# A decoder layer's tail: eight row scalings of ScalarE moved behind the gelus, the row store split 12 and 4, and the W2 load behind it

### What does this kernel compute?

```python
x = _layernorm(x + attention(x, Wq, Wk, Wv, Wo, bo, proj))            # (32, 56, 128), 16 heads of 8, random features
x = _layernorm(x + cross_attention(x, ctx_1024, w_sim, b_sim, W_qv, b_qv))   # ctx (32, 1500, 128)
x = _layernorm(x + experts_ffn(x, ...))

# experts_ffn: a router picks 2 of 8 experts for each row
h = layernorm(x @ Wr1 + br1) * ln_scale + ln_bias
probs = softmax(gelu(h) @ Wr2 + br2)
top_k_probs, top_k_indices = top_k(probs, 2)      # then normed to a sum of 1
for e in range(8):
    x1, x2 = split(x @ W1[e] + b1[e])             # W1[e] (128, 1024)
    output += ((x1 * gelu(x2)) @ W2[e] + b2[e]) * expert_mask[:, :, e]    # W2[e] (512, 128)
```

### What was edited?

The store of rows is split 12 and 4 instead of 8 and 8; the first store waits for the third group of rows instead of the second; W2 is loaded behind it in the queue, and only when all pairs are done. On ScalarE the scaling of groups 2 and 3 moves from between the deviations to behind the last gelu, so that all eight rows of groups 2 to 4 are scaled there.

```diff
-            sp.wait_ge(d_rows_normed, 2)
-            store_rows(0, 8)
-            sp.wait_ge(b_values, PAIRS - 2)
+            sp.wait_ge(d_rows_normed, 3)
+            store_rows(0, 12)
+            sp.wait_ge(b_values, PAIRS)
             for e in range(E):
                 sp.dma_start(w2s[:, e], a["L0_ffn_W2"][e].rearrange("(f p) n -> p f n", p=P)).then_inc(w2_loaded, 16)
             sp.wait_ge(d_rows_normed, len(FINISHED))
-            store_rows(8, PAIRS)
+            store_rows(12, PAIRS)
             sp.wait_ge(r_gates, 1)
...
             hidden_deviations(3)
-            x2_rows(2)
-            x2_rows(3)
             row_deviations(4)
             hidden_deviations(4)
             gelu(2, 1, 4, 6)
             gelu(3, 5, 6, 7)
             gelu(4, 6, 7, 8)
-            x2_rows(4)
+            for n in (2, 3, 4):
+                x2_rows(n)
             act.wait_ge(r_difference, 1)
             act.activation(pw[:, 1], pw[:, 0], ACT.Exp).then_inc(r_exp, 1)
```

### What did one profiled run look like?

How to read it: one execution, slowest core, us unless ns; L and a number is a source line. 1 busy time by engine, 2 the same in 40 slices (tenths; PEclk the granted TensorE clock), 3 DMA queues, 4 the chain that set the end, 5 groups by cost and what they waited for, 6 DMA issues and landing times.

```text
span 437.7 us, 10594 instructions
## 1 busy us (share of the span) xinstructions
PE 382.3 (87%) x3317; PEld 312.2 (71%) x3318; DVE 304.2 (70%) x1004; ACT 254.5 (58%) x653; POOL 134.4 (31%) x204
## 2 busy tenths in 40 slices
PE   8999999989999999999999999921399999999900
PEld 4556666676688888888888887810399999999800
DVE  3899999856765555765576556659457777777725
ACT  3555556645555454885588547663167776666605
POOL 5333321110011111111111101106737777777310
PEclk9999999999999999999999999955589999999965
DMA  5999750000445454545455806022111111112042
GB/s 126 209 247 223 244 213 1 0 1 3 114 108 149 127 139 119 145 111 144 124 140 143 220 8 193 0 70 27 25 34 36 52 49 40 49 44 51 25 145 107
DMA packets 31059, 43.86 MB, mean 100 GB/s; under 512 B 12290, under 2 KB 23685, under 8 KB 31012
## 3 DMA queue, kind: packets, MB, share of 16 engines
q1 hardware_dynamic: 28628, 38.92, 34.1%
q0 software_dynamic: 2240, 4.28, 3.9%
q10 hardware_dynamic: 144, 0.07, 0.1%
HBM read 38.41 MB, written 5.16 MB: 100 GB/s over the span
## 4 chain that ended last, share of the span: by engine, by line
PE 75%; DVE 12%; issue 3%; ACT 3%; POOL 3%; DMA 2%; SPq 0%; DVEq 0%; ACTq 0%; POOLq 0%
PE PS L1310 15%; PE PS L1113 10%; PE PS L1054 9%; PE PS L1084 9%; PE PS L1320 7%; PE PS L1068 5%; PE PS L1144 5%; PE PS L1029 4%; DVE mx L1399 2%; PE PS L985 2%; POOL turned L645 2%; DVE phi L1410 1%; DMA wide<-expert_rows 1%; PE PS L1020 1%; PE PS L996 1%
## 5 line engine op out<-in xcount | busy, mean ns | idle before, releaser
L1310 PE MATMUL PS<-xgT,arena 128*128 128x128 f32 x560 | 70.7, 281 | 0.0
L1310 PEld LDWEIGHTS PS<-xgT,arena 128*128 128x128 f32 x560 | 67.8, 198 | 0.0
L800 ACT ACTIVATE mid<-PS,nm 128x500 f32<-128x500 f32 x48 | 31.9, 674 | 45.5 <-DVE nm L1531 45.5
L1054 PE MATMUL PS<-ident,arena 125*128 125x125 f32 x384 | 51.4, 275 | 1.5 <-DVE turned L1518 0.8
L601 POOL TENSOR_TENSOR rm_all<-rs,nm 128x1 f32<-128x1 f32 x16 | 3.7, 231 | 154.4 <-DVE nm L1531 154.4
L1084 PEld LDWEIGHTS PS<-arena,mid 125*64 125x64 f32 x768 | 42.9, 137 | 8.4 <-issue 8.3
L924 ACT ACTIVATE turned<-PS,b1c 128x128 f32<-128x128 f32 x140 | 39.9, 368 | 11.7 <-PE PS L1310 11.4
L1054 PEld LDWEIGHTS PS<-ident,arena 125*128 125x128 f32 x384 | 41.2, 140 | 7.0 <-issue 3.4
L1747 DVE SCALAR_TENSOR_TENSOR turned<-PS,b1c,turned 128x128 f32<-128x128 f32 x140 | 39.3, 343 | 9.2 <-ACT turned L924 5.2
L1084 PE MATMUL PS<-arena,mid 125*64 125x128 f32 x768 | 45.2, 273 | 0.0
L1113 PE MATMUL PS<-turned,xw 128*64 128x500 f32 x192 | 43.8, 590 | 1.0 <-issue 1.0
(11 more groups left out here) (235 smaller groups left out, 721.4 us busy)
## 6 DMA issues: line engine op xcount, KB each, us to landing
arena<-in_ctx SPq DMA_DIRECT2D x32, 672.0 KB
w1s<-in_L_ffn_W SPq DMA_DIRECT2D x8, 512.0 KB, 8.3
arena<-in_ctx SPq DMA_DIRECT2D x32, 78.0 KB
arena<-in_L_ffn_W SPq DMA_DIRECT2D x8, 256.0 KB, 4.9
x_rows<-zu SPq DMA_DIRECT2D x8, 224.0 KB
wide<-expert_rows SPq DMA_DIRECT2D x4, 320.0 KB, 5.3
wide<-in_x SPq DMA_DIRECT2D x2, 448.0 KB
out<-wide SPq DMA_DIRECT2D x3, 256.0 KB, 2.0
```

What stands on the lines that cost most here:

```text
L1054: last = pe.transpose(psC[:, g % 2, c * JP:(c + 1) * JP], cx[0:JP, k, g // 3, (g % 3) * CG + c], ident[0:JP, 0:JP])
L1310: last = pe.matmul(PS[:, 1 + 2 * u + half, c * P:(c + 1) * P], w1t[:, u, half * F + c * P:half * F + (c + 1) * P], xgT[:, u], start=True, ...
```

### How long did it take before?

| what | value |
|---|---|
| profiled execution: its own time | 439.39 us |
| its span in the trace | 437.7 us |
| TensorE busy | 382.3 us, 87% |
| VectorE busy | 304.2 us, 70% |
| ScalarE busy | 254.5 us, 58% |
| GpSimd busy | 134.4 us, 31% |
| DMA over the span | 43.86 MB, mean 100 GB/s |
| DMA in four slices of 2.5 us from 262.5 us | 28, 254, 312, 248 GB/s |
| DMA in seven slices of 0.75 us from 291.25 us | 119, 193, 189, 153, 242, 179, 129 GB/s |
| DMA in three slices of 0.75 us from 298 us | 51, 51, 48 GB/s |
| the table load of ScalarE ahead of the Exp of line 898 | 290.68 us, 1.28 us |
| the Exp of line 898 | 292.59 us, 0.22 us, after an idle time of 0.62 us that VectorE's difference of logits ended |

### What was expected?

Between 282 and 315 us the router's serial chain on VectorE and GpSimd was taken to bound the kernel, with the DMA queue off the chain. The terms summed to 0; forecast 439.6 us, range 438.8 to 441.6.

### Did it help?

The edit cost 0.67% of the run time.

The changed kernel took 441.97 us (median of 4 runs, 441.80 to 442.21), the kernel before 439.06 us beside it (4 runs, 438.39 to 439.54): a ratio of 1.0067, 95% interval 1.0052 to 1.0083. It is slower by about 2.9 us, beyond the range that was given.

What follows compares the result with a forecast made beforehand.

Steps and rivals of the forecast that it cites:

- ScalarE is off the path: ScalarE behind the gelus: scalings, table load and Exp end at 294.0, VectorE uses the exponential at 295.03; 1.0 us slack.
- The place of the risk: SyncE's queue: all row stores, W2 and the gates now come behind about 291.2 us, when the third group is scaled.
- W2 landed before the experts needed it: W2's loads in the queue: forecast to land before the experts need it.
- Overlap between transfers should bring it to 307 to 309, just ahead of the gather: End of the queue's transfers: overlap was to bring about 311 by rates to 307 to 309, before the gather at 310.80.
- 14.0 us by issue times: SyncE's queue: issues of 12 rows, W2, four rows and gates take 14.0 us in all, last issue ending at 305.3.
- 19.3 us by transfer rates: SyncE's queue: rows 7.3 us, W2 7.3, last rows 2.4, gates 2.3; from 291.7 to about 311.
- The slack left to the gates: Gates' landing ahead of the first gather: slack shrinks from some 10 us to between 0 and 3.
- 12 rows, four stores: First row store in SyncE's queue: some 4.8 us of issue, taken as 3.19 x 1.5.
- W2, eight loads: W2's loads behind the first row store in SyncE's queue: 5.61 us of issue.
- 4 rows, four stores: Last four rows in SyncE's queue, behind W2: 1.6 us of issue.
- gates, four stores: Gates' stores at the end of SyncE's queue: 2.03 us of issue.
- strongest way to slower: Stores and W2 don't overlap, gates land at 312 or later, first gather starts 1 to 2 us later; about 441.0 us.

### Why was the prediction wrong, and what the runs showed in its place?

**The cause of the 2.9 us**: the change puts the 2.1 MB of W2 between ScalarE's late row scalings and the gates' stores. SyncE's queue then has 4.05 MB to move from 291.3 us on, and the last of it, the gates, lands at 313.49 us, while the indices of the first gather are ready at 310.51. The gather, and with it every expert tile, starts 3.60 us late (314.40 instead of 310.80). With W2 loaded ahead of the rows and the rest of the change kept, the kernel took 438.59 us beside 438.49 of the kernel before (ratio 0.9995, 0.9973 to 1.0017), and the gather followed its indices by 0.48 us as before the change.

**What held**: ScalarE is off the path. The exponential ended at 293.95, forecast 294.0, and VectorE used it at 294.97 by its timeline, against 294.95 before the change; with the scalings moved alone the kernel took 438.96 us beside 438.53. The place of the risk held too: the queue, the gates at its end, and the first gather as what waits. And W2 landed before the experts needed it.

**The step that failed** is "Overlap between transfers should bring it to 307 to 309, just ahead of the gather". The forecast had two sums, 14.0 us by issue times (end at 305.3) and 19.3 us by transfer rates added one after the other (end at 311), and settled between them on an overlap that no row showed. The runs showed none: the last bytes moved at about 312.0 and the gates landed at 313.49, 22.2 us after the first issue at 291.28. The slack left to the gates was put at 0 to 3 us, though 307 to 309 would leave 1.8 to 3.8 before 310.80; measured against the end of the indices (310.51) they were 2.98 us late. Term by term:

| term | forecast by issue times | measured issue |
|---|---|---|
| 12 rows, four stores | 4.8 us | 4.40 us |
| W2, eight loads | 5.61 us | 8.50 us |
| 4 rows, four stores | 1.6 us | 2.92 us |
| gates, four stores | 2.03 us | 3.52 us |
| last issue's end to landing | left out | 2.73 us |

Two things were missed. The issue times came from moments with little else to move: W2's eight issues took 5.61 us alone at 263 us and 8.50 behind the row stores, so a sum of such times is too short. And the sum by rates ended where the bytes end, not where the completion is seen. Its bytes were nearly right: in slices of 0.25 us from 306 us the changed kernel's DMA moved its last ones in the slice that ends at 312.0, 1.0 us behind the forecast 311:
```profile
DMA  9999999999999963221778820000000000000000
GB/s 281 274 260 291 287 287 275 258 248 239 186 137 105 102 62 20 16 13 10 53 48 52 57 13 0 0 0 0 0 0 0 0 0 0 0 0 0 0 0 0
```
From there another 1.5 us passed to the landing at 313.49, for which the forecast had no term.

**The slower case**: the prediction's strongest way to slower, at 441.0 us, named this very mechanism with the gates at "312 or later". They landed at 313.49, and GpSimd took 0.91 us from there to the gather against 0.29 from the indices before. So 3.60 us were lost instead of 1 to 2, of which 0.69 came back in the chain's last loads of expert results (4.77 instead of 5.46 us). It should have been the likeliest case, since the sum by rates alone already stood at the gather's time.

**Not order alone, not volume alone, and not one queue.** With the scalings put back early, the same queue order started at 283.50 and cost next to nothing (439.26 us beside 438.53). With W2 behind the gates, the same bytes behind 290 us left the gather in its place, though VectorE then waited 3.38 us for W2 (439.76 us, ratio 1.0028). With the gates issued by ScalarE on its own queue, while W2 was in flight, the kernel still took 440.77 us: 5.69 us passed from the start of the last gate issue to the landing, and the gather started 3.16 us behind the start of its indices instead of 0.48.

| kernel | indices start (us) | first gather starts (us) | gather behind indices (us) | ratio to before |
|---|---|---|---|---|
| before | 310.32 | 310.80 | 0.48 | 1 |
| changed | 310.33 | 314.40 | 4.07 | 1.0067 |
| changed, scalings early as before | 310.44 | 310.92 | 0.48 | 1.0017 |
| before, scalings late | 309.48 | 309.96 | 0.48 | 1.0012 |
| changed, W2 behind the gates | 309.35 | 309.83 | 0.48 | 1.0028 |
| changed, gates on ScalarE's queue | 309.47 | 312.63 | 3.16 | 1.0064 |
| changed, W2 ahead of the rows | 310.77 | 311.25 | 0.48 | 0.9995 |

The starts in each row come from one execution, and executions differ from their first microseconds on: the program's first four wide matmuls took 3.30 to 3.66 us in the four whose indices start from 310.32 us on, and 2.31 to 2.45 us in the three at 309.35 to 309.48. So the starts can't be compared between rows, only the distance between indices and gather.

**What stays open**: the 0.1 to 0.3% by which three of these kernels stand over the one before (their intervals reach down to 1.0008 or less); no wait at the gather answers to it. Single executions of the kernel before differ by more, 437.26 to 439.38 us in 20 runs.

### What carries over to other kernels?

A small store on which the next stage waits belongs ahead of bulk loads that are needed later, and the bulk load belongs where the DMA engines are idle; a queue of its own doesn't replace this. When a queue's work is put behind a late event, add its transfer times from the slices of the DMA, plus the time from the last bytes to the landing (1.5 us here), and compare with the moment of the consumer; issue times of a queue with little in it came out too short here (14.0 us against 19.5). Two moves that are each harmless (a producer moved later, a bulk load moved behind it) use up the same slack together, so slack is to be counted for the pair.

### What did the runs show that was not expected?

- A DMA issue becomes slow when there is DMA work ahead of it. One of W2's eight issues took 0.70 us on average at 263 us (5.61 / 8), 1.06 us behind the row stores (8.50 / 8), up to 1.89 us for one. Of the changed kernel's first four row stores, which found the DMA engines idle, the first took 0.34 us to issue and the fourth 1.81. With the gates on ScalarE's queue one of their issues took 3.68 us, though the bulk was in SyncE's queue.
- The rows' stores run at a lower rate than W2's loads: in the slices of 0.75 us from 288 us of the changed kernel, 183 to 193 GB/s at seven tenths while the first rows alone are moved (four slices from 292.5 us), and 243 to 326 GB/s at eight to nine tenths where W2 is (ten from 300.75 us):
```profile
DMA  0000037777787578799899999999925600000213
GB/s 0 0 0 0 0 98 190 193 185 183 181 238 181 139 185 216 178 293 299 243 296 296 326 307 272 288 260 188 90 16 37 41 0 0 0 0 0 64 29 87
```
  *DMA: Bandwidth & Descriptors* of the Trainium skill, section "Why a DMA increments its semaphore by 16 and not by 1", says that a DMA is spread over the largest number of engines up to 16 that divides the slowest dimension of both its sides. As an estimate by that page, a store from 56 partitions would use 14 of 16 engines and a load to 128 partitions all 16. The seven tenths against nine point the same way, though no run here changed the number of partitions, and the rows are stored where W2 is loaded.
- The chain's last loads of expert results took 5.14 to 5.46 us in the four kernels that had issued all of W2 by 297 us, and 4.62 to 4.77 us in the three that issued the last of it later, in one profile each. Why is not known.
